# A recommendation tower on eight cores: the first weight unit ahead of the integers, z's last transposes between two tiles, two banks for T2

### What does this kernel compute?

```python
e = stack([tbl_f[ids[:, f]] for f in range(8)], axis=1)        # 512 x 8 x 1024, fp32
t = tanh(relu(e[:, not_idx] @ Wn1 + bn1) @ Wn2 + bn2)          # 1024x1024 each
iv = e.at[:, not_idx, :].set(t)
def pair_fuse(pairs, W1, b1, W2, b2):                          # W1 2048x1024, W2 1024x1024
    v = concatenate([iv[:, pairs[:, 0]], iv[:, pairs[:, 1]]], axis=-1)
    return relu(v @ W1 + b1) @ W2 + b2
and_out, or_out = pair_fuse(and_pairs, Wa1, ...), pair_fuse(or_pairs, Wo1, ...)
z = (and_out.sum(1) + or_out.sum(1) + iv of the fields in no pair, summed) / count
h = relu(concatenate([z, dense_ctx], axis=1) @ W_top1 + b_top1)   # 1040x512: T1
h = relu(h @ W_top2 + b_top2)                                     # 512x256: T2
y = h @ W_top3                                                    # 256x1
```

### What was edited?

Four places are touched. The integers' load moves from SyncE's queue to the front of ScalarE's, so the first weight unit is the first transfer that SyncE issues, and constants and extras follow the integers on ScalarE's. In the tail, the transposes of z's third part move from behind T1's tiles 4 and 5 to between them. T2's two column tiles go to two PSUM banks and are summed in another order, with a signal for each, and each ReLU waits for its own. VectorE's register loads, all ahead of L687 before, are spread over places between later operations; the two of the fields come right behind L687.

```diff
--- before.py
+++ after.py
@@ -211,7 +211,7 @@
         z_ps = [acc[0][:, 0:BANK], acc[0][:, BANK:BANK + BANK // 2], acc[1][:, 0:BANK // 2]]
         z_tps = [tps[0][:, 0:2, :].rearrange("p k (j b) -> p (k j) b", j=2), tps[0][:, KH, :].rearrange("p (k b) -> p k b", k=2),
                  tps[0][:, 2, :].rearrange("p (k b) -> p k b", k=2)]
-        h2_ps = [acc[1][:, BANK + f * R:BANK + f * R + R] for f in range(D2 // P)]
+        h2_ps = [acc[1 - f][:, BANK:BANK + R] for f in range(D2 // P)]
         y_ps = acc[1][0:1, BANK // 2:BANK // 2 + R]
 
         ident = con[:, C_IDENT:C_IDENT + P]
@@ -248,7 +248,6 @@
 
         @block.sync
         def _(sp):
-            sp.dma_start(ints_i[:], ints).then_inc(ints_in, 16)
             at = 0
             for u in range(N_UNIT):
                 n = unit_columns(u)
@@ -427,15 +426,13 @@
                 hi_pass(u, z_ps[part], both_of(or2, k0))
                 lo_pass(u, z_ps[part], both_of(or2, k0), u in U_Z).then_inc(unit_used, 1)
 
-            def t1_unit(u):
-                _, k0, tiles, _, _ = UNITS[u]
+            def t1_tile(u, k):
                 pe.wait_ge(raw_in[u % IN_FLIGHT], 16 * (u // IN_FLIGHT + 1))
-                for k in range(k0, k0 + tiles):
-                    for f in range(D1 // P):
-                        at = (k - k0) * D1 + f * P
-                        ins = pe.matmul(h1_ps[f], w_raw[:, RAW_AT[u] + at:RAW_AT[u] + at + P], z[:, k, :], start=False, stop=k == KT - 1 and f % 2 == 1)
-                        if k == KT - 1 and f == 1:
-                            ins.then_inc(h1_done, 1)
+                for f in range(D1 // P):
+                    at = RAW_AT[u] + (k - UNITS[u][1]) * D1 + f * P
+                    ins = pe.matmul(h1_ps[f], w_raw[:, at:at + P], z[:, k, :], start=False, stop=k == KT - 1 and f % 2 == 1)
+                    if k == KT - 1 and f == 1:
+                        ins.then_inc(h1_done, 1)
                 return ins
 
             def z_transposes(part):
@@ -450,27 +447,38 @@
             z_transposes(0)
             o2_unit(U_Z[1])
             pe.wait_ge(z_set, 1)
-            t1_unit(U_T1).then_inc(unit_used, 1)
-            t1_unit(U_T1 + 1).then_inc(unit_used, 1)
+            for k in range(KH):
+                ins = t1_tile(U_T1 + k // 2, k)
+                if k % 2 == 1:
+                    ins.then_inc(unit_used, 1)
             z_transposes(1)
-            for u in range(U_T1 + 2, U_Z[2] + 1):
+            for u in range(U_Z[2] - 2, U_Z[2] + 1):
                 o2_unit(u)
             pe.wait_ge(z_set, 2)
-            t1_unit(U_Z[2] + 1).then_inc(unit_used, 1)
+            t1_tile(U_Z[2] + 1, 4)
             z_transposes(2)
+            t1_tile(U_Z[2] + 1, 5).then_inc(unit_used, 1)
             pe.wait_ge(z_set, 3)
-            t1_unit(U_T2 - 2).then_inc(unit_used, 1)
-            t1_unit(U_T2 - 1).then_inc(h1_done, 1)
-
-            for u in (U_T2, U_T2 + 1):
-                pe.wait_ge(raw_in[u % IN_FLIGHT], 16 * (u // IN_FLIGHT + 1))
-                pe.wait_ge(h1_set, u - U_T2 + 1)
-                for i in range(2):
-                    for f in range(D2 // P):
-                        at = RAW_AT[u] + i * D2 + f * P
-                        ins = pe.matmul(h2_ps[f], w_raw[:, at:at + P], h1[:, 2 * (u - U_T2) + i, :],
-                                        start=u == U_T2 and i == 0 and f == 0, stop=u == N_UNIT - 1 and i == 1 and f == D2 // P - 1)
-            ins.then_inc(h2_done, 1)
+            t1_tile(U_T2 - 2, 6).then_inc(unit_used, 1)
+            t1_tile(U_T2 - 1, 7).then_inc(h1_done, 1)
+
+            def t2_product(k, f):
+                u = U_T2 + k // 2
+                at = RAW_AT[u] + k % 2 * D2 + f * P
+                return pe.matmul(h2_ps[f], w_raw[:, at:at + P], h1[:, k, :], start=k == 0, stop=k == D1 // P - 1)
+
+            pe.wait_ge(raw_in[U_T2 % IN_FLIGHT], 16 * (U_T2 // IN_FLIGHT + 1))
+            pe.wait_ge(h1_set, 1)
+            t2_product(0, 0)
+            t2_product(1, 0)
+            t2_product(0, 1)
+            pe.wait_ge(raw_in[(U_T2 + 1) % IN_FLIGHT], 16 * ((U_T2 + 1) // IN_FLIGHT + 1))
+            pe.wait_ge(h1_set, 2)
+            t2_product(2, 0)
+            t2_product(3, 0).then_inc(h2_done, 1)
+            t2_product(1, 1)
+            t2_product(2, 1)
+            t2_product(3, 1).then_inc(h2_done, 1)
             for f in range(D2 // P):
                 pe.wait_ge(h2_set, f + 1)
                 ins = pe.matmul(y_ps, con[:, C_W3 + f:C_W3 + f + 1], h2[:, f, :], start=f == 0, stop=f == D2 // P - 1)
@@ -478,6 +486,7 @@
 
         @block.scalar
         def _(act):
+            act.dma_start(ints_i[:], ints).then_inc(ints_in, 16)
             act.dma_start(con[:], consts).then_inc(consts_in, 16)
             act.dma_start(extras_raw[:], extras).then_inc(extras_in, 16)
 
@@ -600,8 +609,8 @@
                 act.wait_ge(h1_done, h + 1)
                 act.activation(h1[:, 2 * h:2 * h + 2, :], tps[1][:, h * KH, :].rearrange("p (f b) -> p f b", f=2),
                                ACT.Relu).then_inc(h1_set, 1)
-            act.wait_ge(h2_done, 1)
             for f in range(D2 // P):
+                act.wait_ge(h2_done, f + 1)
                 act.activation(h2[:, f, :], h2_ps[f], ACT.Relu, bias=con[:, C_B2 + f:C_B2 + f + 1]).then_inc(h2_set, 1)
             act.wait_ge(y_done, 1)
             act.copy(y_row[:], y_ps).then_inc(y_set, 1)
@@ -678,16 +687,15 @@
             dve.tensor_copy(w_rest[R:P, :], by_pair[R:P, :, 1]).then_inc(rest_weights, 1)
             dve.wait_ge(rest_weights, 1)
 
-            field = [dve.value_load(ints_i[0:1, I_FIELD + j:I_FIELD + j + 1], min_val=0, max_val=NF - 1) for j in range(2)]
-            dve.wait_ge(entry_set, 1)
-            slot = [dve.value_load(slot_entry[0:1, s:s + 1], min_val=0, max_val=NE - 1) for s in range(NPAIR)]
-
 
             dve.wait_ge(extras_hi, 1)
             dve.scalar_tensor_tensor(out=ex[:], in0=ex_hi[:].bitcast(F32), scalar=extras_raw[:, X_LESS:X_LESS + 1],
                                      in1=extras_raw[:, 0:X_W], op0=ALU.mult, op1=ALU.add).then_inc(extras_lo, 1)
+            field = [dve.value_load(ints_i[0:1, I_FIELD + j:I_FIELD + j + 1], min_val=0, max_val=NF - 1) for j in range(2)]
             weights_lo(0)
             add_rest(1)
+            dve.wait_ge(entry_set, 1)
+            slot = [dve.value_load(slot_entry[0:1, s:s + 1], min_val=0, max_val=NE - 1) for s in range(2)]
             for g in range(2, NG):
                 dve.wait_ge(emb_tp, 2 * g + 2)
                 dve.tensor_copy(entries[:, halved(1), 2 * g:2 * g + 2, :].rearrange("p k j b -> p k (j b)"),
@@ -705,8 +713,11 @@
                 weights_lo(1 + h)
             weights_lo(3)
             add_rest(3)
+            slot += [dve.value_load(slot_entry[0:1, s:s + 1], min_val=0, max_val=NE - 1) for s in range(2, 3)]
             weights_lo(4)
+            slot += [dve.value_load(slot_entry[0:1, s:s + 1], min_val=0, max_val=NE - 1) for s in range(3, 4)]
             weights_lo(5)
+            slot += [dve.value_load(slot_entry[0:1, s:s + 1], min_val=0, max_val=NE - 1) for s in range(4, NPAIR)]
             dve.wait_ge(hid_hi, 1)
             dve.tensor_tensor(hid[:, LO, halved(0), :], tps[0][:, halved(0), :], hid[:, HI, halved(0), :].bitcast(F32),
                               ALU.subtract).then_inc(hid_lo, 1)
```

### What did one profiled run look like?

How to read it: one execution, slowest core, us unless ns; L and a number is a source line. 1 busy time by engine, 2 the same in 40 slices (tenths; PEclk the granted TensorE clock), 3 DMA queues, 4 the chain that set the end, 5 groups by cost and what they waited for, 6 DMA issues and landing times.

```text
span 130.0 us, 1633 instructions; the slowest of 8 cores (128.1 to 130.0 us)
## 1 busy us (share of the span) xinstructions
PE 115.0 (88%) x587; PEld 94.2 (72%) x587; DVE 94.5 (73%) x100; ACT 82.5 (63%) x86; POOL 4.3 (3%) x8
## 2 busy tenths in 40 slices
PE   0796369999999992999999999999989998999893
PEld 0794257788877870778888868867867984799891
DVE  0820975799798896789999879976779997917100
ACT  3073836964987679959967797765579686316012
POOL 0660000000000000000000000000000000000000
PEclk9999955599999999779999999999999999999998
DMA  6799999999999999999999999999999999994000
GB/s 75 177 294 302 319 330 348 330 340 358 343 345 345 353 330 338 343 353 343 345 338 345 338 352 343 328 310 323 342 336 339 331 342 332 306 340 178 30 0 0
DMA packets 7538, 38.56 MB, mean 297 GB/s; under 512 B 975, under 2 KB 1103, under 8 KB 4204
## 3 DMA queue, kind: packets, MB, share of 16 engines
q1 hardware_dynamic: 6786, 36.23, 83.3%
q0 software_dynamic: 576, 2.10, 5.3%
q10 hardware_dynamic: 170, 0.16, 0.4%
HBM read 38.48 MB, written 0.00 MB: 296 GB/s over the span
## 4 chain that ended last, share of the span: by engine, by line
PE 50%; DMA 39%; ACT 4%; issue 2%; DVE 1%; POOLq 1%; POOL 1%; ACTq 0%
DMA w_raw<-stream 29%; PE acc L291 22%; PE acc L298 14%; DMA e_rows<-table,e_idx 9%; PE tps L436 6%; ACT w_hi L489 2%; PE tps L306 2%; PE acc L302 2%; DMA ints_i<-ints 2%; PE acc L471 2%; PE tps L445 1%; PE tps L311 1%; POOL e_rows L273 1%; POOLq L118 1%; DVE w_lo L623 1%
## 5 line engine op out<-in xcount | busy, mean ns | idle before, releaser
L623 DVE TENSOR_TENSOR w_lo<-w_raw,w_hi 128x2048 fp32r<-128x2048 f32 (+2 forms) x39 | 73.7, 1906 | 13.4 <-ACT w_hi L489 13.0
L489 ACT CAST w_hi<-w_raw 128x2048 fp32r<-128x2048 f32 (+2 forms) x39 | 62.0, 1600 | 19.7 <-DMA w_raw<-stream 17.1
L298 PE MATMUL acc<-w_lo,or 128*128 128x512 f32 (+1 forms) x56 | 14.2, 367 | 0.7 <-DVE w_lo L623 0.7
L291 PE MATMUL acc<-w_hi,or 128*128 128x512 f32 (+1 forms) x56 | 14.6, 373 | 0.0
L298 PEld LDWEIGHTS acc<-w_lo,or 128*128 128x128 f32 x56 | 9.6, 188 | 3.4 <-DVE w_lo L623 1.9
L291 PE MATMUL acc<-w_hi,and_first 128*128 128x512 f32 x32 | 9.4, 430 | 2.6 <-ACT and_first L497 2.6
L291 PEld LDWEIGHTS acc<-w_hi,or 128*128 128x128 f32 x56 | 9.3, 189 | 2.1 <-issue 0.9
L316 PE MATMUL tps<-con 128*128 128x128 f32 x36 | 6.7, 375 | 4.0 <-DMA con<-consts 4.0
L306 PE MATMUL tps<-con,e_rows 128*128 128x128 f32 x32 | 6.1, 354 | 4.4 <-DMA e_rows<-table,e_idx 4.4
L291 PEld LDWEIGHTS acc<-w_hi,and_first 128*128 128x128 f32 x32 | 6.6, 211 | 4.5 <-ACT and_first L497 3.1
L316 PEld LDWEIGHTS tps<-con 128*128 128x128 f32 x36 | 6.5, 203 | 4.0 <-DMA con<-consts 4.0
(11 more groups left out here) (106 smaller groups left out, 126.7 us busy)
## 6 DMA issues: line engine op xcount, KB each, us to landing
w_raw<-stream SPq DMA_DIRECT2D x26, 1024.0 KB, 16.4
w_raw<-stream SPq DMA_DIRECT2D x14, 512.0 KB, 17.8
w_raw<-stream SPq DMA_DIRECT2D x6, 256.0 KB, 16.0
con<-consts ACTq DMA_DIRECT2D x1, 102.5 KB, 3.2
e_rows<-table,e_idx POOLq DMA_INDIRECT x4, 9.4
extras_raw<-extras ACTq DMA_DIRECT2D x1, 48.5 KB
top_sb<-top SPq DMA_DIRECT2D x1, 38.2 KB
ints_i<-ints SPq DMA_DIRECT2D x1, 8.5 KB, 2.2
```

The costliest lines, as they stand in the source:

```text
L291: ins = pe.matmul(dst, x_of(i), w_hi[:, HI_AT[u] + i * n:HI_AT[u] + (i + 1) * n], start=False, stop=stop and i == tiles - 1)
L298: ins = pe.matmul(dst, x_of(i), w_lo[:, RAW_AT[u] + i * n:RAW_AT[u] + (i + 1) * n], start=False, stop=stop and i == tiles - 1)
L489: act.copy(w_hi[:, HI_AT[u]:HI_AT[u] + n], w_raw[:, RAW_AT[u]:RAW_AT[u] + n]).then_inc(hi_set, 1)
L623: dve.tensor_tensor(w_lo[:, RAW_AT[u]:RAW_AT[u] + n], w_raw[:, RAW_AT[u]:RAW_AT[u] + n], w_hi[:, HI_AT[u]:HI_AT[u] + n].bitcast(F32), ALU. ...
```

### How long did it take before?

| what | value |
|---|---|
| time, median of 3 runs | 132.63 us (132.18 to 132.96) |
| profiled execution: its own time | 131.97 us |
| profiled execution: span of its slowest core (core 5) | 130.0 us (all cores: 128.1 to 130.0) |
| PE, DVE, ACT busy | 115.0, 94.5, 82.5 us |
| transfers | 38.56 MB, mean 297 GB/s |
| mean granted TensorE clock, core 5 | 0.943 |

### What happened to the run time?

The kernel now needs 2.5% more time.

| what | before | after |
|---|---|---|
| median, us | 132.49 (131.87 to 133.25, 6 runs) | 139.5 (135.63 to 144.66, 6 runs) |
| ratio | | 1.0253, 95% interval 1.0194 to 1.0312 |
| span of the slowest core in the profile | 130.0 | 133.5 |

In three of the six executions after the change two cores of one die were granted a TensorE clock of 0.81 to 0.83 (142.79 to 144.66 us); the ratio leaves such executions out, and the other three took 135.63, 135.84 and 136.20 us. So the kernel became 2.5% slower, about 3.4 us, where some 0.8 us less was forecast.

What follows compares the result with a forecast made beforehand. The prediction took the weight stream at the head and a TensorE chain at the end as bounds. It summed 0.25 + 0.35 + 0.25, or 0.85 us off 132.63, to 131.8 us, between 130.9 and 132.8.

Steps and rivals of the forecast that it cites:

- The step that failed: At the head: the integers' load, 2.22 us from SyncE's queue, should take about as long from ScalarE's.
- The way to the other side: At the head: integers' packets queue behind the first unit's, land about 2 us later, hold the gather; 133.6 us; slower: 0.12.
- The gain at the head: At the head: first weight unit issued at 0.75 us, not 1.17; stream gains up to 0.42 us, 0.25 counted.
- what moves the start of the stream moves everything behind it: In the weight stream: transfers are backlogged from the start, so an earlier start should move all behind it; no separate size.
- The register loads: On VectorE before L687: spreading eight loads of some 0.66 us gives nothing; four, about 2.7 us, vanish in a later wait.
- The tail: At the kernel's end, on TensorE's chain: 0.35 us from the wait for z's copy and 0.25 us behind T2.
- The wait for the copy of z: In T1's last tiles: the wait goes once tile 5 runs behind z's transposes, saving 0.35 us.
- The second bank with a ReLU of its own: Behind T2: only the second ReLU remains; about 0.2 us of ReLUs and half of y's products go, 0.25 us in all.

### Why was the prediction wrong?

**Main cause.** The kernel is slower because the integers' load, now issued from ScalarE's queue at the same moment as the first 1 MB weight unit from SyncE's, shares the transfer engines with that unit. It took 7.22 us instead of 2.22, and everything of the gather hangs on it: TensorE's last transposes of gathered rows started at 26.58 us instead of 19.25. With this load alone moved to ScalarE's queue the kernel took 137.18 us (ratio 1.0334); with it alone put back, and all else as changed, the time was 131.52 (0.9926). The difference between that and the whole change, 1.0253, is 4.3 us, which is all of the loss and the gain of the other parts too.

**The step that failed** is "the integers took 2.22 us and should take about as long from the other queue". In its sum the prediction took the queue for the thing that carries the load and did not count what would be on the engines beside it. Before the change the unit was issued 0.42 us behind the integers on the same queue, and by 2.25 us all their rows were through and none of the unit's. With both issued at 0.75 us from two queues, 84 packets of one queue and 84 of the other passed in the same 3 us. The integers are 128 rows of 68 bytes and the unit 128 rows of 8 KB, so with one for one the small load ends when the large one does (7.2 and 7.0 us after their issue). When the unit was held until the integers had landed, they took 1.6 us from ScalarE's queue.

**The way to the other side**, small packets held up by the first unit's, was named as the strongest rival, but priced too low: integers about 2 us late and a kernel of 133.6 us. They were 5.0 us late, taking turns with the unit's rows rather than standing behind them. The last gathered group was 7.3 us late (26.54 against 19.21 us), since it was issued 5.0 us later and took 13.55 us instead of 11.23; why it took longer no run shows. TensorE won back 2.3 us of waits between 30 and 110 us, and the late unit on the chain landed 4.27 us later. A chance of 0.12 for slower was too small for a term that rested on one unchecked row.

**The gain at the head**, 0.25 us for an earlier stream, did not come: by 30 us the transfers were 1.80 MB behind instead of ahead, since SyncE waits for the first two gathered groups before it issues units 1 and 2. The prediction held that what moves the start of the stream moves everything behind it. That is not refuted and not quite shown: with the first unit issued 1.20 us later than in the kernel that has the integers back on SyncE's queue, and the integers quick in both, the ratio to the kernel before was 0.9992 instead of 0.9926, some 0.9 us, and the two intervals overlap a little.

**The register loads** behaved as forecast. With them spread and the integers in their old place nothing was lost: 131.52 us against 132.53 before. That run cannot tell whether they gained a tenth or two. The prediction put four of them between the low parts of units 3 to 5; two of these four stand behind unit 5's.

**The tail** was right in kind. The wait for the copy of z was priced at 0.35 us and the stretch from tile 4 to T2 became 0.57 us shorter (4.55 to 3.98): besides the wait, the restart behind it is gone, as the two tiles behind the wait had taken 2.00 us where the two ahead of it had taken 1.73. The second bank with a ReLU of its own was priced at 0.25 and gave 0.20 us (0.90 to 0.70). Together 0.77 where 0.60 was forecast, and about 1.0 us (0.5 to 1.5) in the timed runs with the integers put back.

### What carries over to other kernels?

A small load on which a chain hangs should have its rows through before a bulk transfer's first. Another queue alone does not protect it: here the two queues took turns by packet, not by bytes. Two ways worked: the small load 0.42 us ahead on the same queue (2.22 us), and the bulk held until the small load had landed from the other queue (1.61 us). Giving the first away cost 4.3 us. Count the rows of the small load, not its bytes: 128 rows of 68 bytes waited like 128 rows of 8 KB. And a change of four parts is best timed part by part: this one hides a 0.7% gain under a loss of 3.3%.

### What did the runs show of the hardware?

- Two queues with work moved the same number of packets in 3 us, 84 and 84, while their bytes were 0.01 and 0.69 MB. The Trainium skill's page "DMA: Bandwidth & Descriptors", section "Queues, rings and completion order", says that each engine takes turns among its queues at packet granularity; as far as counts by queue can show it, the trace agrees. That page of the Trainium skill gives about 9 to 17 descriptors (the pieces of a transfer) as a typical packet, and with a row as a descriptor the measurement differs: 128 rows on 16 engines are about 8 rows for each, and the counts of the two queues stay even within 1 us (23 and 22, 33 and 33), so the turns here were of about one row.
- The same load, from the same queue, took 1.61 to 1.95 us without a unit beside it, 5.65 to 7.89 with one unit, and 6.61 to 8.99 with units following without a pause.
- The last 0.5 MB group of the gather took 9.66 us from issue to landing with the integers on time, 13.55 with them late, and 21.81 with them late and the stream let in ahead of it. In the last case the kernel took 147.09 us, so the waits that hold the stream back for the gather are worth their idle engines here.
